# A six-stage network on one core: causal projection weights prepared during the routed blocks, projection by token halves, one contraction tile less in plain fp32, deeper row gathers

### What does this kernel compute?

```python
x = x + 0.5 * ffn(layernorm(x))      # 16 experts, top 4 per token, one shared expert
x = x + attn(layernorm(x))           # 32 heads, 8 kv heads, head dim 16, rope, causal
x = x + 0.5 * ffn(layernorm(x))
# then a butterfly layer, a full attention layer, a butterfly layer

# ffn:  z = silu(x Wg) * (x Wu);  out = sum over chosen experts of cw * (z Wd), plus the shared expert
# attn: qkv = x Wqkv + b;  rope(q), rope(k);  softmax(q k / 16, causal) v;  out = ctx Wd + b
```

### Which lines change?

- `PLAIN` goes from 2 to 1: one contraction tile more of each expert's gate and up weights is split, and one less is multiplied in plain fp32.
- Row gathers use eight buffers instead of four and run six blocks ahead instead of three; buffers are laid into memory that is free at that time (the normalised rows, the attention's own tiles, the transposed halves).
- In the routed stage that comes before the attention, the projection weights are loaded behind the last expert's weights, and split by ScalarE and VectorE behind the last block's product.
- After a routed stage the second sum is loaded by ScalarE's queue, beside SyncE's. GpSimd adds two tiles ahead, VectorE takes the moments right after the statistics, and the norm follows one tile behind instead of four.
- The causal projection goes by token halves: all features of the first 512 tokens, then all of the second, starting when five tiles are turned.
- Keys of the first group are loaded while the projection still runs, the first queries over two queues; constants are converted in the projection; a fill of ones goes ahead of the maxima on GpSimd.
- The output projection's weights are loaded and split, and its bias is added, by GpSimd within the attention groups, and its tiles are turned, multiplied and added in one pipeline.

```diff
-RING = 4
+RING = 8
+AHEAD = 6
-PLAIN = 2
+PLAIN = 1
...
 class Shared
-    def load_x(self, sp, rows, more=None):
+    def load_x(self, eng, rows, second=False):
...
         for t in range(T):
+            eng.dma_start((self.xn if second else self.x)[:, t, :], rows[t * P:(t + 1) * P, :]).then_inc(self.x_tile[t], 16)
...
 def normalise_vector
-        for t in range(T + NORM_LAG):
+        lag = 1 if m.two_parts else NORM_LAG
+        for t in range(T + lag):
...
-            if 0 < t <= T:
-                dve.wait_ge(nm.stats, t)
-                moments(t - 1)
-            if t >= NORM_LAG:
-                normalise(t - NORM_LAG)
+                dve.wait_ge(nm.stats, t + 1)
+                moments(t)
+            if t >= lag:
+                normalise(t - lag)
...
 def rstd_gpsimd
         add_parts(m, pool, nm, 0)
+        add_parts(m, pool, nm, 1)
     for g in range(T // RSTD_TILES):
-        if two_parts and g + 1 < T:
+        if two_parts and 0 < g < T - 1:
             add_parts(m, pool, nm, g + 1)
...
 routed_blocks, sync
+            if m.w_qkv is not None:
+                sp.dma_start(m.w_qkv[:, :, :], m.dram["w_qkv"]).then_inc(m.qkv_in, 16)
+            sp.wait_ge(scattered[0], 16 * len(range(0, NB, 2)) + scattered_start[0])
+            m.load_x(sp, acc_rows[0])
...
 routed_blocks, gpsimd
-            for b in range(-3, NB + 3):
-                if there(b + 3):
-                    if b > 0:
-                        pool.wait_ge(z_done, b)
+            for b in range(-AHEAD, NB + 3):
+                n = b + AHEAD
+                if there(n):
+                    if n >= RING:
+                        pool.wait_ge(z_done, n - RING + 1)
...
 routed_blocks, scalar
+            if m.w_qkv is not None:
+                act.wait_ge(m.qkv_in, 16)
+                act.wait_ge(y_done, NB)
+                for k in range(KT):
+                    nc.scalar.copy(m.qkv_hi[:, k, :], m.w_qkv[:, k, :]).then_inc(m.qkv_half, 1)
+            for a in range(2):
+                act.wait_ge(scattered[a], 16 * len(range(a, NB, 2)) + scattered_start[a])
+            m.load_x(act, acc_rows[1], second=True)
...
 causal_attention_layer, gpsimd of the projection
-                    nc.gpsimd.memset(v_all[:, :, :, :], 0.0).then_inc(v_init, 1)
-                    for k in range(KT):
-                        pool.wait_ge(w_half, k + 1)
-                        nc.gpsimd.tensor_tensor(w_lo[:, k, :], w_raw[:, k, :], w_hi[:, k, :].bitcast(F32),
-                                                ALU.subtract).then_inc(w_ready, 1)
...
 causal_attention_layer, tensor of the projection
+                    for t in range(HALF_T + 1):
+                        transpose_tile(m, pe, nm, xp[t % 2], t)
+                    unit(0)
+                    transpose_tile(m, pe, nm, xp[(HALF_T + 1) % 2], HALF_T + 1)
+                    transpose_tile(m, pe, nm, xp[(HALF_T + 2) % 2], HALF_T + 2)
+                    unit(1)
+                    rotate(0)
+                    transpose_tile(m, pe, nm, xp[(HALF_T + 3) % 2], HALF_T + 3)
+                    for n in range(2, UNITS + 1):
+                        if n < UNITS:
+                            unit(n)
+                        if n - 1 in number:
+                            rotate(n - 1)
...
 causal_attention_layer, gpsimd of the attention, once in each of the eight groups
+                    def prepare_dense(g):
...
+                        if g < KT:
+                            raw = wd_raw[:, g % (KT // 2), :]
+                            nc.gpsimd.tensor_copy(wd_hi[:, g, :], raw).then_inc(wd_half, 1)
+                            pool.wait_ge(wd_half, g + 1)
+                            nc.gpsimd.tensor_tensor(wd_lo[:, g, :], raw, wd_hi[:, g, :].bitcast(F32),
+                                                    ALU.subtract).then_inc(wd_ready, 1)
+                        nc.gpsimd.tensor_tensor(m.x[:, g, :], m.x[:, g, :], b_out[:, :], ALU.add).then_inc(x_biased, 1)
...
 causal_attention_layer, output projection
+                    pe.wait_ge(wd_ready, KT)
+                    for t in range(T + 1):
+                        if t < T:
+                            transpose_tile(m, pe, cm, xp[t % 2], t, ready=False)
+                        if t >= 1:
+                            pe.wait_ge(cm.xt_lo, t)
...
+                            product(nc, yp[(t - 1) % 2][:, :], [(m.xt_hi[:, k, rows], m.xt_lo[:, k, rows], wd_hi[:, k, :],
+                                                                 wd_lo[:, k, :]) for k in range(KT)]).then_inc(y_done, 1)
```

More of the change, by code:

```diff
@@ L36 @@
 EARLY = 3
-PLAIN = 2
+PLAIN = 1
 SPLIT = KT - PLAIN
 ROW = H + E
+HEADS, KV, HD = 32, 8, 16
+QPK = HEADS // KV
+WQ = (HEADS + 2 * KV) * HD
 ROUTE_COLS = 2 * T - 1 + TOPK + E
@@ L219, in moe_layer @@
         raw = sb("raw", [P, RAW * W_COLS])
-        silu = [sb(f"silu{s}", [P, FI]) for s in range(2)]
+        spare = []
+        if m.w_qkv is not None:
+            spare = [m.v_all[:, :, :, :].rearrange("p t a d -> p (t a d)"), m.ks[:, 2 * KT * WQ:KV * S].bitcast(F32)]
+        silu = [part[:, 0:FI] for part in spare] + [sb(f"silu{s}", [P, FI])[:, :] for s in range(len(spare), 2)]
+        m.in_spare = [part[:, at:at + ROW] for part in spare for at in range(FI, part.shape[1] - ROW + 1, ROW)]
         z = [sb(f"z{s}", [P, FI]) for s in range(2)]
@@ L625, in pb, with down_buffers @@
             return ctx.enter_context(nc.psum_tensor(f"{name}_{what}", shape, dt))
-        rows = [sb(f"rows{s}", [P, ROW]) for s in range(RING)]
-        out_rows = [sb(f"out_rows{s}", [P, H]) for s in range(OUTS)]
-        xt_plain = [sb(f"xt_plain{s}", [P, PLAIN, P]) for s in range(2)]
+        out_rows = [m.xn[:, s, :] for s in range(OUTS)]
+        xn_half = m.xn[:, OUTS:T, :].rearrange("p t h -> p (t h)")
+        IN_XN = 3
+        rows = [xn_half[:, s * ROW:(s + 1) * ROW] for s in range(IN_XN)] + m.in_spare
+        rows += [sb(f"rows{s}", [P, ROW])[:, :] for s in range(len(rows), RING)]
+        xt_plain = [xn_half[:, IN_XN * ROW + s * PLAIN * P:IN_XN * ROW + (s + 1) * PLAIN * P].rearrange("p (k c) -> p k c", k=PLAIN)
+                    for s in range(2)]
         w_hi = [sb(f"w_hi_{s}", [P, SPLIT, 2 * FI], F32R) for s in range(2)]
         w_lo = [sb(f"w_lo_{s}", [P, SPLIT, 2 * FI], F32R) for s in range(2)]
-        down_hi = [sb(f"down_hi{s}", [P, IT, H], F32R) for s in range(4)]
-        down_lo = [sb(f"down_lo{s}", [P, IT, H], F32R) for s in range(4)]
+        def down_buffers(what, half, early):
+            spare = [half[:, k:k + IT, H:2 * H] for k in range(0, KT, IT)]
+            if early is None:
+                return spare + [sb(f"down_{what}{s}", [P, IT, H], F32R)[:, :, :] for s in range(2)]
+            flat = early[:, :, :].rearrange("p k w -> p (k w)")
+            return spare[:1] + [flat[:, s * IT * H:(s + 1) * IT * H].rearrange("p (i h) -> p i h", i=IT) for s in range(3)]
+        down_hi = down_buffers("hi", m.xt_hi, m.qkv_hi)
+        down_lo = down_buffers("lo", m.xt_lo, m.qkv_lo)
         gu = [pb(f"gu_{s}", [P, CH]) for s in range(2)]
@@ L841, in _ @@
             run(dve, step)
+            if m.w_qkv is not None:
+                dve.wait_ge(y_done, NB)
+                for k in range(KT):
+                    dve.wait_ge(m.qkv_half, k + 1)
+                    nc.vector.tensor_tensor(m.qkv_lo[:, k, :], m.w_qkv[:, k, :], m.qkv_hi[:, k, :].bitcast(F32),
+                                            ALU.subtract).then_inc(m.qkv_ready, 1)
 def butterfly_layer(m, name, out):
@@ L1253, in _, with causal_attention_layer @@
                 next_stats(m, dve, x_done, t + 1, t)
-def causal_attention_layer(m, name):
+def causal_attention_layer(m, name, split):
     nc = m.nc
@@ L1314, in causal_attention_layer, with v_units @@
             part_out = [sem(f"part_out{s}") for s in range(NPB)]
-            UNITS = WQ // P * NCH
-            V_UNITS = (UNITS - NCH, UNITS)
-            TURN = [n for n in range(UNITS) if not V_UNITS[0] <= n < V_UNITS[1]]
+            FEATS = WQ // P
+            UNITS = FEATS * NCH
+            TURN = [n for n in range(UNITS) if n % FEATS < FEATS - 1]
             number = {n: r for r, n in enumerate(TURN)}
+            KEYS = [r for r, n in enumerate(TURN) if n % FEATS == 0]
+            HALF_T = T // NCH
+            def v_units(n):
+                return (n + 1) // FEATS
             with nc.Block() as block:
@@ L1330, in _ @@
                     m.clear_stale(sp)
-                    for n in TURN:
-                        j, c = divmod(n, NCH)
-                        r = number[n]
+                    for r, n in enumerate(TURN):
+                        c, j = divmod(n, FEATS)
                         row = j * P
@@ L1337, in _ @@
                                      part[r % NPB][:, :, :]).then_inc(part_out[r % NPB], 16)
+                        if r == KEYS[-1] + 1:
+                            for k in KEYS:
```

(150 more changed lines are left out.)

185 lines of the change are left out of this document (83 added, 102 removed).

### What does the profiler show before the change?

How to read it: one execution, slowest core, us unless ns; L and a number is a source line. 1 busy time by engine, 2 the same in 40 slices (tenths; PEclk the granted TensorE clock), 3 DMA queues, 4 the chain that set the end, 5 groups by cost and what they waited for, 6 DMA issues and landing times. The chain is left out here.

```text
span 1365.6 us, 22222 instructions
## 1 busy us (share of the span) xinstructions
PE 1144.0 (84%) x5800; PEld 723.2 (53%) x5801; DVE 837.1 (61%) x1527; ACT 665.5 (49%) x1218; POOL 537.6 (39%) x578
## 2 busy tenths in 40 slices
PE   5979999996284899999985796999999808777687
PEld 4747677674173344444424584676776605465454
DVE  4857777773455787777722565777777524445542
ACT  3136666663232277777772222666666503334133
POOL 4325555553673233333324324455555442050130
PEclk9979999998587699999998797999999957979879
DMA  9256989555405440000001454689955550010001
GB/s 349 100 203 156 241 238 248 100 104 90 183 35 133 95 89 2 1 1 1 1 1 39 181 189 170 179 206 264 253 107 100 81 167 0 4 37 0 20 12 62
DMA packets 63497, 151.64 MB, mean 111 GB/s; under 512 B 12560, under 2 KB 17488, under 8 KB 58832
## 3 DMA queue, kind: packets, MB, share of 16 engines
q1 hardware_dynamic: 40224, 99.83, 21.4%
q0 software_dynamic: 22592, 50.27, 19.4%
q10 hardware_dynamic: 624, 0.85, 0.4%
HBM read 105.75 MB, written 44.97 MB: 110 GB/s over the span
## 5 line engine op out<-in xcount | busy, mean ns | idle before, releaser
L715 POOL DMA_INDIRECT moe_acc_rows<-moe_out_rows,moe_token_of x94 | 165.4, 1760 | 196.5 <-ACT moe_out_rows L790 190.4
L1782 DVE TENSOR_REDUCE causal_top<-causal_mx 128x1 f32<-128x512 f32 (+3 forms) x384 | 192.0, 550 | 58.6 <-PE causal_mx L1634 50.5
L1746 ACT ACTIVATE causal_prob<-causal_sc 128x512 f32<-128x512 f32 (+3 forms) x384 | 169.9, 492 | 73.2 <-PE causal_sc L1652 70.7
L819 DVE TENSOR_TENSOR moe_w_lo<-moe_raw,moe_w_hi 128x1024 fp32r<-128x1024 f32 x94 | 115.1, 1225 | 112.7 <-ACT moe_w_hi L778 99.6
L730 PE MATMUL moe_gu<-moe_raw,moe_xt_plain 128*128 x376 | 180.5, 603 | 2.4 <-ACT moe_w_hi L778 2.4
L1631 PE MATMUL causal_mx<-causal_ks,causal_qs 96*128 (+4 forms) x384 | 130.9, 351 | 19.2 <-DMA causal_qs<-causal_parts 15.7
L778 ACT CAST moe_w_hi<-moe_raw 128x1024 fp32r x94 | 98.2, 1045 | 95.2 <-issue 90.8
L1652 PE MATMUL causal_sc<-causal_qs,causal_ks 99*128 (+3 forms) x384 | 123.7, 333 | 2.3 <-ACT causal_prob L1746 1.7
L708 POOL DMA_INDIRECT moe_rows<-moe_xn_rows,moe_token_of x94 | 93.3, 992 | 75.2 <-DVE moe_z L828 31.8
L822 DVE TENSOR_TENSOR moe_down_lo<-moe_raw,moe_down_hi 128x1024 fp32r<-128x1024 f32 x94 | 114.5, 1218 | 0.0
L735 PE MATMUL moe_gu<-moe_w_hi,xt_hi 128*128 128x512 f32 x188 | 112.7, 600 | 0.0
(11 more groups left out here) (273 smaller groups left out, 2425.0 us busy)
## 6 DMA issues: line engine op xcount, KB each, us to landing
moe_raw<-in_w_gu SPq DMA_DIRECT2D x34, 1024.0 KB
moe_raw<-in_w_down SPq DMA_DIRECT2D x34, 512.0 KB
causal_qs<-causal_parts SPq DMA_DIRECT2D x42, 128.0 KB, 3.3
moe_acc_rows<-moe_zeros SPq DMA_DIRECT2D x2, 2304.0 KB, 15.2
moe_acc_rows<-x SPq DMA_DIRECT2D x18, 256.0 KB, 2.0
moe_xn_rows<-xn SPq DMA_DIRECT2D x2, 2048.0 KB, 10.9
x<-moe_acc_rows SPq DMA_DIRECT2D x16, 256.0 KB, 5.3
xn<-moe_acc_rows SPq DMA_DIRECT2D x16, 256.0 KB, 5.9
```

Of the source, the lines that this page charges most:

```text
L715: pool.indirect_dma_start(acc_rows[a], bass.IndirectOffsetOnAxis(ap=token_of[:, b - 3:b - 2].bitcast(U32), axis=0), out_rows[(b - 3) % OUT ...
L819: nc.vector.tensor_tensor(w_lo[1 - s][:, :, :], raw[:, bass.ds(at + SPLIT_AT, GU_COLS - SPLIT_AT)].rearrange("p (k n) -> p k n", k=SPLIT), ...
L1746: nc.scalar.activation(prob[u % 2][:, h, o:CH], sc[(u * QPK + h) % BANKS][:, o:CH], ACT.Exp, scale=SCALE).then_inc(exp_done, 1)
L1782: nc.vector.tensor_reduce(top[:, kc, t, h:h + 1], mx[i % BANKS][:, 0:w], AX.X, ALU.max).then_inc(mx_read, 1)
```

### How long did it take before?

| | |
|---|---|
| time, median of 3 | 1367.78 us (1367.69 to 1369.11) |
| profiled execution, its own time | 1367.37 us |
| its span | 1365.6 us |
| TensorE matmul busy | 1144.0 us (84%) |
| VectorE busy | 837.1 us (61%) |
| ScalarE busy | 665.5 us (49%) |
| GpSimd busy | 537.6 us (39%) |
| TensorE busy between 190 and 220 us (routed blocks) | 30.00 us, granted clock 1.00 |
| TensorE busy between 334 and 346 us | 0.00 us |
| TensorE busy between 425 and 440 us | 1.00 us |
| matmuls waiting for gathered rows, both routed stages | 12.9 us |

### Did it help?

Run time went down by 3.4%.

The changed kernel takes 1321.62 us (median; 1320.97 to 1323.34) against 1367.9 us: a ratio of 0.9662, 95% interval 0.9645 to 0.9679, 46 us less. Its profiled execution has a span of 1319.7 us. TensorE is busy for 1125.6 us (85%), VectorE 892.7 (68%), ScalarE 713.0 (54%), GpSimd 578.7 (44%).

The account below looks back on a forecast made before the run. It saw TensorE waiting on other engines at stage handovers and busy throughout the 94 routed blocks. Handovers 46 us and gathers 3 us off, 17 us given back by the smaller plain part: 1368 - 49 + 17, about 1336 us, range 1312 to 1358.

Parts of the forecast that it names:

- The plain tile: Routed blocks: one plain tile fewer takes a block from 5.15 to 5.34 us, giving back 17 us over 94 blocks.
- The way to the other side: Routed blocks: VectorE and ScalarE, coupled, stretch a block by 0.55 us, giving back 52 us; chance of slower 0.09.
- The gathers: Routed blocks: deeper row gathers give perhaps 3 us.
- The handover into the causal stage: Routed stage 1 to causal projection: first projection product moves from 379.98 to near 356, 24 us earlier.
- second queue: Handover into the causal stage: loading over two queues takes off about 4 us.
- The norm's loop: Handover into the causal stage: 2.98 us per tile falls to about 2.1, about 7 us over eight tiles.
- The early start on half the tokens: Causal projection: the first product needs only five tiles instead of eight, part of its 24 us.
- Keys, queries and constants earlier: Ahead of the attention: loading these early saves about 4 us.
- Output projection and butterfly: First output product can start near 728 instead of 738.84, saving 8 us; handover from routed stage 2 saves about 10 us.

### Why was the prediction right, and where its steps were wrong?

The forecast was 1336 us, faster, between 1312 and 1358; the kernel took 1321.6. The direction held, and that the total was within the range is partly luck: the routed blocks came out some 27 us better than forecast, and the handover into the causal stage and what follows it some 13 us worse. The 46 us came from four places: the two routed stages (12.6 us), the handover into the causal stage (16.4), the start of its output projection (10), and the handover into the butterfly (8.6); less than 2 us went the other way in between.

**The plain tile: wrong sign.** The prediction had a routed block go from 5.15 to 5.34 us, between the 5.2 that it worked out for ScalarE and the 5.45 for VectorE, whose low half of 1.22 us would stretch to 1.83, and gave back 17 us for it. The block went to 4.98 us. With two plain tiles put back alone, the block is 5.15 us again and the kernel takes 1333.3 us. So TensorE set the pace before and after: it is busy for 30.00 of every 30 us, and swapping a plain tile (two passes of 0.43 us) for three products of halves (0.23 us each) saves it about 0.17 us a block, as the prediction itself had worked out at 0.16. Four sizes misled it. The low half was scaled in proportion to its length; it took 1.76 us instead of 1.83, because part of the 1.22 us does not grow. The sum of VectorE's work grew by 0.40 us a block instead of 0.61 (from 3.88 to 4.28 us, first start to last end), partly because a wait of 0.12 us inside it closed. And its 1.27 us of idle time was taken to hold 1.00 us of register loads, by analogy with ScalarE's; in the changed kernel VectorE idles only 0.70 us, and that wait is ended by ScalarE's rounding, so whatever its own loads cost is at most 0.70. ScalarE's work, put at 0.69 us more a block, grew by 0.54 (its rounding from 1.05 to 1.48 us, the turned rows from 0.37 to 0.48), and its wait of 0.61 us ahead of the silu took that up. The way to the other side, both engines coupled and 52 us given back, did not come; by the prediction's own terms it ends near 1371 us (1368 - 49 + 52), not 1373, and 5.34 is 0.19 us above 5.15, not 0.18.

**The gathers: undersized.** The prediction gave them 3 us. Taken alone they are worth nothing: with two plain tiles, gathers six blocks ahead leave the blocks where they were. But without them the plain tile's gain is lost: with gathers three blocks ahead the kernel takes 1332.5 us, since rows then have 6.4 us to land where the median landing is 6.1 and the longest 12.0, and TensorE waits 24 us for them against 15. In the kernel before 7.9 us of lead had just sufficed: one block waited for rows, 0.8 us. The block that is 0.17 us shorter explains only a small part of the 1.5 us of lead lost. A gather is issued right behind a scatter, which now takes 2.3 us instead of 1.76, and the scatter waits for ScalarE's copy of a product, which stands behind a rounding of 1.48 us instead of 1.05; the traces show these times, and no run alters one of them alone. So the two parts are one: the gain of the plain tile needs the deeper prefetch. Together they save 15.6 us in the blocks. Over the whole routed stages it is 12.6, as their starts and ends took 3.1 us longer. Not all of that is the change's: from the last output product to the first block's silu of the second routed stage, this profiled execution took 86.8 us, and those of four other kernels with the same code there 84.1 to 84.6. At the kernel's start the norm's new order costs time: the first router product comes at 23.5 us, before at 22.7, and at 22.3 with the old order put back.

**The handover into the causal stage: oversized, and partly undone by the change itself.** Norm, second queue and early weights were to bring the first product 24 us forward. From the last scatter they brought 16.4 (46.8 to 30.4 us). That the product nonetheless came at 357.4 us, with 356 forecast, is luck: the routed stage ahead of it ended 6.2 us earlier, where the prediction had it end later. The norm's loop fell nearly as predicted, from 2.98 us a tile to 2.24, with 2.1 assumed; between the last scatter and the first sum, where the second queue acts, it became 2.8 us less instead of 4. The largest gap is a new wait: ScalarE was made to wait for the swap matrix, which only a later product needs and whose load lands at 348 us, ahead of rounding the first turned tile, ready at 343.3. With those conversions moved behind the tiles the kernel takes 1314.6 us, and the first product comes 5.5 us sooner behind the first sum. The Trainium skill (DMA: Bandwidth & Descriptors, "Issuing engines are not separate DMA queues") says that transfers started from different engines run on the same DMA engines and that a second issuer saves issue time only. The trace agrees: the handover's loads land after 6.4 and 7.5 us instead of 5.3 and 5.9, and the swap matrix, issued behind eight of them, after 10.8. The DMA issues of the kernel before (first two lines) and of the changed one, with KB each and us to landing:

```profile
x<-moe_acc_rows SPq DMA_DIRECT2D x16, 256.0 KB, 5.3
xn<-moe_acc_rows SPq DMA_DIRECT2D x16, 256.0 KB, 5.9
...
x<-moe_acc_rows SPq DMA_DIRECT2D x16, 256.0 KB, 6.4
xn<-moe_acc_rows ACTq DMA_DIRECT2D x16, 256.0 KB, 7.5
...
causal_swap_raw<-in_swap ACTq DMA_DIRECT2D x1, 64.0 KB, 10.8
```

**The early start on half the tokens: worth less than thought.** The prediction counted on five tiles instead of eight. With all eight turned first, the first product is 5.3 us later but the time is not measurably different (ratio 0.9643 against 0.9662); in the trace 3.3 us of the lead are left at the first attention product. Part of the reason is that the first unit (one block of features) of the early start runs almost wholly at the granted clock of 0.50 (1.2 GHz), after a stretch in which TensorE was mostly idle (busy for 4.0 of 14 us), and takes 5.2 us; with all tiles turned first, the clock rises to 1.00 some 2 us into that unit, and it takes 3.8. Turns of later tiles also stand between the first units.

**Keys, queries and constants earlier: nothing on balance.** The 4 us forecast between the projection and the attention did not come: from the first projection product to the first attention product it is 59.7 us against 59.0. Behind the last store the early loads do show: from its issue to the first attention product it takes 10.2 us (406.9 to 417.1) instead of 12.6 (426.4 to 439.0). But queries still leave only when the last part is stored and the stage has ended, and the chain ahead of that store got longer: from the last projection product to the last store's issue it takes 8.4 us (398.5 to 406.9) instead of 6.2 (420.2 to 426.4), and the products themselves take 0.9 us more. A reason for the longer chain lies in the order of the program, which no run alters alone: before, two units without rotation ran behind the last rotated one and hid its chain; by halves only one does.

**Output projection and butterfly: near the forecast.** 10 us for 8 forecast, and 8.6 for 10. From the last product of the values to the first output product it took 17.5 us, with loads and splits in between, and now takes 6.7. In the second handover the old order of the norm, put back alone, returns 5.4 us in the trace (32.0 instead of 26.6 us from the first sum to the butterfly's first product); the time, 2 us more, is too coarse to confirm it. No run takes the second queue, the early weights or the parts of the output projection alone; their shares are read from the timelines and not shown by experiment.

### What carries over to other kernels?

Where one engine is busy without a gap, ask first what the change does to that engine; a helper engine close to the limit is priced from its own waits and who ends them, not by another engine's idle time. A prefetch measured in steps loses lead in microseconds when the bottleneck's step gets shorter, and more so when what stands ahead of its issue gets longer, so measure its lead anew and compare it with the longest landing, not the median. A wait placed early in an in-order engine for something needed late (here constants for a later product) stalls all that stands behind it: put it where its data is used.

### Not expected of the hardware

The scatters with addition, which GpSimd issues, went from 1760 ns (mean) to 2218, and back to 1769 with two plain tiles put back; with short gathers alone they stayed at 2234. In the blocks they now start while VectorE is at the weights' second low half, which reads two tiles in SBUF: a scatter from 195.85 us on meets one that runs from 195.46 to 196.68, and takes 2.29 us, where at the end of a stage, with VectorE idle, one takes 1.55.

```profile
195.46 1.22 DVE L850 TENSOR_TENSOR qkv_lo<-moe_raw,qkv_hi 128x1024 fp32r<-128x1024 f32 x1
...
195.85 2.29 POOL L735 DMA_INDIRECT moe_acc_rows<-xn,moe_token_of  x1 [1.38 <-DMA moe_acc_rows<-xn,moe_token_of]
```

The overlap is 0.83 us, and the excess 0.74. The Trainium skill (SBUF — State Buffer, "Who interferes with whom") says that a VectorE instruction with two SBUF inputs contends with a GpSimd instruction that reads SBUF. The trace agrees: in the kernel before, in the changed one, and with two plain tiles put back, nearly all scatters that no such subtraction of VectorE overlaps take 1.55 us, those overlapped by 0.3 us take 1.76, and those overlapped by 0.8 us take 2.3, four of them in the kernel before. No run moves the overlap alone. With gathers six blocks ahead it cost nothing that shows, as GpSimd has idle time in every block; with gathers three blocks ahead it takes 0.5 us of their lead.
